# The third state pair's multiply moved from VectorE to ScalarE and GpSimd in a Mamba scan

**Trace summary.** One profiled execution on the slowest core, in us unless ns is written; L12 is line 12 of the kernel. 1 busy time (PEld: TensorE's weight loads), 2 busy tenths in 40 slices (PEclk: granted clock), 3 DMA queues, 4 the chain that ended last, 5 costly groups with the idle time before them and its releaser, 6 DMA issues.

```text
span 2373.0 us, 36116 instructions
## 1 busy us (share of the span) xinstructions
PE 2168.3 (91%) x13420; PEld 1159.6 (49%) x13420; DVE 1942.8 (82%) x2255; ACT 1354.9 (57%) x2968; POOL 1434.7 (60%) x714
## 2 busy tenths in 40 slices
PE   8999999999988888888888898888887899999999
PEld 5666665575533333333333333333332466666557
DVE  6666657647699999999999999999999666665674
ACT  4555553434566766767677676767665455555333
POOL 3333322213488989989898988989897243334130
PEclk9999999999999999999999999999998899999999
DMA  3000001000200000000000000000000000000000
GB/s 131 1 1 1 1 18 40 1 1 0 93 13 1 1 4 5 14 1 1 3 5 14 1 1 1 7 3 1 1 1 14 1 1 1 1 1 1 0 1 18
DMA packets 9402, 24.17 MB, mean 10 GB/s; under 512 B 1360, under 2 KB 5808, under 8 KB 8208
## 3 DMA queue, kind: packets, MB, share of 16 engines
q1 hardware_dynamic: 9232, 21.87, 2.5%
HBM read 20.82 MB, written 1.05 MB: 9 GB/s over the span
## 4 chain that ended last, share of the span: by engine, by line
PE 49%; DVE 30%; issue 18%; ACT 2%; POOL 1%; DMA 0%; DVEq 0%; POOLq 0%
DVE ps L1311 14%; DVE arena L1316 8%; PE ps L385 6%; PE ps L368 5%; PE ps L396 5%; PE ps L409 5%; PE ps L688 4%; PE ps L1068 3%; PE ps L1000 3%; PE ps L416 2%; PE ps L373 2%; PE ps L663 2%; DVE arena L757 2%; PE ps L650 2%; DVE arena L759 2%
## 5 line engine op out<-in xcount | busy, mean ns | idle before, releaser
L1424 POOL TENSOR_TENSOR arena<-arena 128x1280 f32<-128x1280 f32 x256 | 757.9, 2965 | 119.5 <-DVE arena L1316 119.5
L1316 DVE TENSOR_TENSOR_SCAN arena<-arena,ps 128x640 f32<-128x640 f32 x512 | 761.3, 1487 | 17.7
L1068 PE MATMUL ps<-arena,rep 32*128 32x320 f32 x2048 | 420.1, 486 | 149.6 <-DVE arena L1316 140.1
L1239 ACT ACTIVATE arena<-ps 128x638 f32<-128x638 f32 x512 | 358.5, 700 | 296.7 <-PE ps L1060 283.5
L603 POOL TENSOR_TENSOR arena<-arena 128x1024 f32<-128x1024 f32 x128 | 242.3, 1893 | 413.4 <-DVE arena L522 413.4
L1060 PE MATMUL ps<-arena,rate 32*128 32x320 f32 x2048 | 420.1, 487 | 0.0
L1311 DVE TENSOR_TENSOR ps<-ps,arena 128x640 f32<-128x640 f32 x512 | 415.1, 811 | 3.7 <-PE ps L1068 3.5
L483 ACT ACTIVATE arena<-ps,arena 128x256 f32<-128x256 f32 x512 | 235.5, 473 | 258.3 <-DVE arena L516 258.3
L291 DVE COPY arena<-ps 128x512 f32<-128x512 f32 x436 | 288.4, 684 | 111.7 <-PE ps L409 75.0
L1068 PEld LDWEIGHTS ps<-arena,rep 32*128 32x128 f32 x2048 | 156.3, 185 | 416.6 <-DVE arena L1316 339.4
L288 ACT ACTIVATE arena<-ps 128x512 f32<-128x512 f32 (+2 forms) x380 | 200.6, 530 | 220.5 <-PE ps L668 74.6
(11 more groups left out here) (167 smaller groups left out, 3364.0 us busy)
## 6 DMA issues: line engine op xcount, KB each, us to landing
bq<-in_bq SPq DMA_DIRECT2D x5, 1024.0 KB, 7.3
bo<-in_bo SPq DMA_DIRECT2D x3, 1024.0 KB, 13.6
m<-in_mtaps SPq DMA_DIRECT2D x4, 512.0 KB, 6.4
resid<-in_x SPq DMA_DIRECT2D x4, 256.0 KB, 4.2
wk<-in_wk SPq DMA_DIRECT2D x2, 512.0 KB, 4.3
wv<-in_wv SPq DMA_DIRECT2D x2, 512.0 KB, 7.2
wo<-in_wo SPq DMA_DIRECT2D x2, 512.0 KB, 8.3
wf<-in_wf SPq DMA_DIRECT2D x2, 512.0 KB, 9.2
```

The costliest lines, as they stand in the source:

```text
L1068: mm = nc.tensor.matmul(ps_u(n, k), rep[rows, q * 8:q * 8 + 8, :].rearrange("p e n -> p (e n)"), B["u"][rows, p, i, :], start=True, stop=True)
L1239: nc.scalar.activation(B["da"][:, n % DEEP, :, 1:SEQ], ps_dt_pair[:, :, 1:SEQ], ACT.Exp).then_inc(s["da"], 1)
L1316: nc.vector.tensor_tensor_scan(whole(B["h"], n % HDEEP), whole(B["da"], n % DEEP), ps_dbu(n), 0.0, ALU.mult, ALU.add).then_inc(s["h"], 1)
L1424: nc.gpsimd.tensor_tensor(both, both, B["csb"][:, p:p + 1, :].to_broadcast([P, 4, SEQ]), ALU.mult).then_inc(s["hc"], 2)
```

**Old kernel.**

| | before |
|---|---|
| device time, median of 3 (lowest, highest) | 2375.22 us (2374.37, 2375.26) |
| profiled execution: its time, its span | 2374.76 us, 2373.0 us |
| granted TensorE clock, mean | 0.988 |
| busy over the span: PE, DVE | 2168.3 us (91%), 1942.8 us (82%) |
| busy over the span: ACT, POOL | 1354.9 us (57%), 1434.7 us (60%) |
| span 1200 to 1400 us: PE, DVE, ACT, POOL | 174.65, 196.14, 134.75, 182.53 us |
| chain that ended last | PE 49%, DVE 30%, issue 18%, ACT 2%, POOL 1% |
| GpSimd's multiply by C, 128 x 1280, 256 times | 2965 ns each |

**Reference program.**

```python
for l in range(4):                                   # 4 layers, 8 sequences each
    x = rmsnorm(h, norm_w[l])
    ...                                              # xi, z, dt, Bm, Cm by projections and a convolution
    dA = exp(dt[..., None] * A)                      # 256 channels x 16 states
    dBu = dt[..., None] * Bm[:, :, None, :] * xi[..., None]
    def step(hs, t):
        da, dbu, c = t
        hs = da * hs + dbu
        return hs, einsum('bes,bs->be', hs, c)
    _, ys = scan(step, h0, (dA, dBu, Cm))
    h = h + (ys + xi * Dp) * silu(z) @ op_w.T
```

**Patch.** For state 2 of each sequence ScalarE copies the spread u from PSUM to SBUF (`ucopy`) and GpSimd multiplies it there by B (`apart`). The spread of u for state 3 is issued as soon as the copy is done, at the end of TensorE's state 2, into the banks that the copy emptied, and apart from the spread of dt for state 4. VectorE multiplies and scans state 3 first and then scans state 2 from SBUF. From state 3 on the parity of the PSUM banks is flipped, and so it is for the first states of every other sequence.

```diff
+APART = 2
...
+            B["apart"] = m1[:].rearrange("p h c -> p (h c)")[:, CONV * 2 * P + 2 * P:CONV * 2 * P + 2 * P + 2 * SEQ]
...
-        def ps_u(n, k):
-            return ps[:, 2 * (n % 2) + k, 0:SEQ]
+        def ps_at(n, g):
+            return 2 * ((n + g + (1 if n > APART else 0)) % 2)
+        def ps_u(n, g, k):
+            return ps[:, ps_at(n, g) + k, 0:SEQ]
...
@@ TensorE, burst
-                pe.wait_ge(s["h"], k + 3)
+                if n != APART + 1:
+                    pe.wait_ge(s["h"], k + {APART + 2: 2, APART + 3: 2}.get(n, 3))
...
-                spread_u(n, p)
+                if n != APART + 1:
+                    spread_u(n, g, p)
@@ TensorE, states, between back and front
+                    if g is not None and n == APART:
+                        pe.wait_ge(s["ucopy"], g + 1)
+                        spread_u(n + 1, g, p)
@@ ScalarE, decay
-                act.wait_ge(s["h"], k + 1)
+                act.wait_ge(s["h"], k + (2 if n == APART + DEEP else 1))
@@ ScalarE, states, before decay
+                    if g is not None and n == APART:
+                        act.wait_ge(s["ufull"], g * STATES + n + 1)
+                        act_copy(B["apart"].rearrange("p (k t) -> p k t", k=2), ps_u_pair(n, g)).then_inc(s["ucopy"], 1)
@@ VectorE: the multiply and scan as before are now scan(n, g, p)
+            def scan_apart(g):
+                dve.wait_ge(s["apart"], g + 1)
+                dve.wait_ge(s["da"], g * STATES + APART + 2)
+                dve.wait_ge(s["yfull"], g * 8 + (APART // 2 + 1))
+                nc.vector.tensor_tensor_scan(whole(B["h"], APART % HDEEP), whole(B["da"], APART % DEEP), B["apart"], 0.0, ALU.mult, ALU.add).then_inc(s["h"], 1)
...
+                        if n == APART:
+                            scan(n + 1, g, p)
+                        elif n == APART + 1:
+                            scan_apart(g)
+                        else:
+                            scan(n, g, p)
@@ GpSimd, states, before the multiply by C
+                        if n == APART - 1:
+                            pool.wait_ge(s["ucopy"], g + 1)
+                            pool.wait_ge(s["bev"], g + 1)
+                            apart = B["apart"].rearrange("p (k t) -> p k t", k=2)
+                            nc.gpsimd.tensor_tensor(apart, apart, B["bsb"][:, p, :].unsqueeze(1).to_broadcast([P, 2, SEQ]), ALU.mult).then_inc(s["apart"], 1)
```

More of the change, by code:

```diff
@@ L149, in program @@
                             "sq xw ms lnv rs hn conv cv xr xe xl xs xi z_full z zr ze zl zg zs xd_full x96 bfull bev cfull cev "
-                            "pick zdt_full abs relu er e w l v q s1 s2 dt u dtfull ufull da dbu h hc yfull yg o_full resid")
+                            "pick zdt_full abs relu er e w l v q s1 s2 dt u dtfull ufull ucopy da dbu apart h hc yfull yg o_full resid")
         fin = phase("fin", "sq ms lnv rs xn")
@@ L923, in program, with ps_u_pair, ps_dbu @@
         ALL = LAYERS * BATCH
-        def ps_u(n, k):
-            return ps[:, 2 * (n % 2) + k, 0:SEQ]
[L931 to L935, removed]
+        def ps_at(n, g):
+            return 2 * ((n + g + (1 if n > APART else 0)) % 2)
+        def ps_u(n, g, k):
+            return ps[:, ps_at(n, g) + k, 0:SEQ]
+        def ps_u_pair(n, g):
+            return ps[:, ps_at(n, g):ps_at(n, g) + 2, 0:SEQ]
+        def ps_dbu(n, g):
+            return ps[:, ps_at(n, g):ps_at(n, g) + 2, :].rearrange("p k c -> p (k c)")[:, 0:2 * SEQ]
         ps_dt = (ps[:, 4, 0:SEQ], ps[:, 5, 0:SEQ])
@@ L1061, in spread_dt, with spread_u @@
                 mm.then_inc(s["dtfull"], 1)
-            def spread_u(n, p):
+            def spread_u(n, g, p):
                 i, r, q = quarter(n)
@@ L1067, in spread_u @@
                     rows = rows_of(r + k)
-                    mm = nc.tensor.matmul(ps_u(n, k), rep[rows, q * 8:q * 8 + 8, :].rearrange("p e n -> p (e n)"), B["u"][rows, p, i, :], start=True, stop=True)
+                    mm = nc.tensor.matmul(ps_u(n, g, k), rep[rows, q * 8:q * 8 + 8, :].rearrange("p e n -> p (e n)"), B["u"][rows, p, i, :], start=True, stop=True)
                 mm.then_inc(s["ufull"], 1)
@@ L1293, in front, with scan @@
                     nc.vector.scalar_tensor_tensor(c, c, 0.0, cv, ALU.max, ALU.min).then_inc(s["s2"], 1)
+            def scan(n, g, p):
+                k = g * STATES + n
+                dve.wait_ge(s["ufull"], k + 1)
+                nc.vector.tensor_tensor(ps_dbu(n, g).rearrange("p (k t) -> p k t", k=2), ps_u_pair(n, g), B["bsb"][:, p, :].unsqueeze(1).to_broadcast([P, 2, SEQ]),
+                                        ALU.mult).then_inc(s["dbu"], 1)
+                dve.wait_ge(s["dbu"], g * (STATES - 1) + n + (0 if n > APART else 1))
+                dve.wait_ge(s["da"], k + 2)
+                dve.wait_ge(s["yfull"], g * 8 + (n // 2 + 1))
+                nc.vector.tensor_tensor_scan(whole(B["h"], n % HDEEP), whole(B["da"], n % DEEP), ps_dbu(n, g), 0.0, ALU.mult, ALU.add).then_inc(s["h"], 1)
+            def scan_apart(g):
[3 more added lines that the diff above has]
+                nc.vector.tensor_tensor_scan(whole(B["h"], APART % HDEEP), whole(B["da"], APART % DEEP), B["apart"], 0.0, ALU.mult, ALU.add).then_inc(s["h"], 1)
             def gate(i, g, p):
@@ L1306, in states @@
                     if g is not None:
-                        k = g * STATES + n
                         if n == 0:
                             dve.wait_ge(s["bev"], g + 1)
[L1310 to L1316, removed]
+                        if n == APART:
[4 more added lines that the diff above has]
+                            scan(n, g, p)
                         if n == 10:
```

**Effect.** Run time went up by 1.2%.

The changed kernel takes 2402.35 us (median of 4 runs, 2399.42 to 2402.69) against 2374.80 us before (4 runs, 2373.68 to 2375.26). The ratio is 1.0116, 95% interval 1.0104 to 1.0129: 27.5 us, or 1.2%, slower.

The account below looks back on a forecast made before the run. VectorE is nearly always busy, but TensorE's reduction was taken to set the gate, about 0.5 us later: 0.5 x 32 = +16 us. Predicted 2390 us, slower by 0.6%, range 2366 to 2402 us.

Parts of the forecast that it names:

- Where VectorE is the bound: Mamba stage: VectorE nearly always busy; one multiply of sixteen less saves at most 0.8 us a sequence, 25 us over 32.
- Where TensorE stands: Ahead of the gate: TensorE has 0.4 us slack, its reduction moves 0.9 us, the gate starts about 0.5 us later.
- The copy: ScalarE's copy of u, free to start at 1211.11, should cost 0.70 us, so the fourth spread starts near 1211.85.
- The split of the spreads: TensorE's spreads of u and dt run apart; four matmuls alone take no less than both together, adding about 0.7 us.
- The step that failed: VectorE's own order: it could have taken the gate near 1216.5, after the fourth multiply at 1212.7, 0.81 us and two scans.
- extra multiply: On GpSimd: about half of its 2.97 us one, falling where GpSimd waited for scans.

**Why the direction was right and the size was not.**

The change makes the kernel 27.5 us slower (1.2%), forecast were 15 us (0.6%); the measured 2402.35 us lie just above the range of 2366 to 2402 us.

**The main cause.** The gate that closes a sequence is a VectorE multiply. It needs TensorE's last reduction, and VectorE does it between its work for states 3 and 4 of the next sequence. The change makes it start 0.76 us later (7.41 instead of 6.65 us after the scan of state 0), and a sequence without a drop of TensorE's clock takes 38.37 instead of 37.62 us: 24 us over 32 sequences. Two things hold that gate back, and each alone costs most of it. TensorE's last reduction ends at 7.18 instead of 6.28 us, since it waits for ScalarE's copy and runs the spreads of u and dt one after the other. And the scan of state 2, which now reads both inputs from SBUF, ends at 7.49 us, since GpSimd's multiply by C holds it: 2.69 us instead of 1.49 us. With only that scan put back to reading PSUM the kernel stayed at 1.0119 of the time before. With only half of one convolution left out of TensorE's work ahead of the gate it stayed at 1.0109, though its reduction then ended at 6.33 us. With both it was at 0.9974.

**Where VectorE is the bound, right.** The forecast said that a state costs VectorE 0.81 us and 1.49 us and that one multiply less frees at most 0.8 us of a sequence. With the scan reading PSUM and half of the convolution left out, 0.39 us of it shows (37.23 against 37.62 us).

**Where TensorE stands, right.** The forecast gave the reduction 0.4 us of slack and moved its end by 0.9 us, to 7.16 us after the scan of state 0 (1217.3 against 1210.14). The trace has 7.18 us. The copy took 0.70 us as forecast. Only the slack was a little less than 0.4 us: where the gate waits for the reduction, it starts 0.07 us behind the reduction's end. Taken for itself this term has the forecast's size. With the scan reading PSUM, so that TensorE alone holds the gate back, the gate stood 0.60 us later than before the change and a sequence took 38.08 us, 0.46 us more, where 0.5 us was forecast.

**The split of the spreads, right.** Four row-tiled matmuls alone were said to take as long as eight, 0.7 us more in all. With the split alone in the kernel before, each half held TensorE 0.74 us, the reduction's end moved from 6.28 to 7.00 us and the kernel took 13 us more. The Trainium skill, TensorE: Matmul & The Clock Gate, "Part 3: Packing small matmuls — row/col tiling", says that small matmuls in different row groups run concurrently and that a pack spans about one matmul plus a few ns for each tile. By that, half a pack costs as much as a whole one, and this trace agrees: 0.74 us for a lone half, 0.75 us for the two together.

**The step that failed.** The forecast said that VectorE itself could have taken the gate near 1216.5, 6.4 us after the scan of state 0: the fourth multiply, then 0.81 us and two scans. That sized the scan of state 2, which the change makes read SBUF twice, by the scans that read PSUM. It took 2.69 us instead of 1.49 us, so VectorE is ready for the gate only at 7.41 us, later than TensorE, and sets it. That is worth 0.29 us of a sequence (38.37 us, against 38.08 us with that scan reading PSUM), 9 us over 32 sequences, of the 12.5 us by which the forecast was short; the rest is not settled (see below). The gate itself moves only 0.16 us between these two kernels; the other 0.13 us comes at VectorE's softplus operation (L1307) later in the sequence, behind which the next multiply starts 19.50 us after the gate with the scan from PSUM and 19.64 us after it with the change.

**GpSimd, wrong in its consequence.** Its extra multiply was said to fall where it waited for scans. It did, but it moved GpSimd's multiply by C from 2.4 to 3.2 us after the scan of state 0, over the start of the very scan that now needs SBUF twice (4.8 us). Unmoved it would, by an estimate from its 2.9 us, still have ended at 5.3 us, 0.5 us into that scan. That it is GpSimd's operation that holds the scan is shown by a run in which that multiply by C waited until the scan was done: the scan then took 1.47 us with both inputs still in SBUF. The kernel as a whole lost by it (2623.50 us, about 7 us a sequence), as GpSimd fell behind; 2.6 us of the 7 are VectorE's softplus operation, which GpSimd then held in 31 of 32 sequences. The Trainium skill, SBUF — State Buffer, "Who interferes with whom", says that a VectorE instruction with two SBUF inputs contends with a GpSimd instruction that reads SBUF, and that whoever issues first has the shared ports for its whole instruction. This case agrees: the scan from SBUF ended 1.34 us after GpSimd did, while a scan with one input in PSUM kept its 1.49 us beside the same operation.

**A sign that stood in the trace before.** VectorE's one other operation with all operands in SBUF in this stage, the minimum and maximum of the softplus (L1293), takes 0.83 us as a rule. In two of the 32 sequences GpSimd had started first, and there it took 3.4 us. In the one shown it ended at 671.65, and GpSimd was done at 670.97 (timeline of the kernel before); the other one took 40.76 us from gate to gate instead of 37.62.

```profile
668.09 2.88 POOL L1424 TENSOR_TENSOR arena<-arena 128x1280 f32<-128x1280 f32 x1
...
668.24 3.41 DVE L1293 SCALAR_TENSOR_TENSOR arena<-arena 128x640 f32<-128x640 f32 x1 [0.44 <-POOL arena L1394]
```

**What stays open.** The medians differ by 27.5 us, the profiled spans by 24.0. The profiled execution of the change was its fastest, 2399.42 us; the other three took 2402.25 to 2402.69 us. One more sequence in which GpSimd comes first at the softplus operation would be 3.1 us, but these three were not traced, and their granted clocks of 0.988 and 0.989 say nothing against it or for it. With the scan from PSUM an undisturbed sequence is 0.29 us shorter and the medians do not show that gain. Its four times rise as their granted clocks fall, from 0.986 to 0.983, which points at drops of TensorE's clock; why that kernel has more of them was not tried.

**What to carry to other kernels.**

Before work is moved off a saturated engine, list every chain that ends at the next point where that engine must wait for another: here TensorE's chain had 0.4 us of slack before the move, it and VectorE's chain both ended later after it, and shortening either alone gave back at most 0.29 of the 0.75 us a sequence. Look at where the moved operand lands: a VectorE operation that read PSUM and SBUF and now reads SBUF twice can be held for the rest of whatever GpSimd is doing, so put it where GpSimd is idle, or keep one input in PSUM. Splitting a pack of row-tiled matmuls can cost as much as adding one, here 0.74 us.

**What the runs showed of the hardware.**

- A VectorE scan of 640 columns took 1.46 to 1.49 us with one input in PSUM, GpSimd busy or not, and 1.47 us with both in SBUF and GpSimd idle; with GpSimd in the middle of a 2.9 us multiply in SBUF it ended about 1.35 us after that multiply in all 32 sequences. It goes the other way too: in the kernel before, GpSimd's multiply that starts 0.1 us after the SBUF operation of VectorE takes about 3.5 instead of 2.9 us.
- TensorE's granted clock fell to 0.50, the 1.2 GHz level, for stretches of about 3 us in the Mamba stage, and one of these stretches is shown here, with TensorE busy in 1.52 of the 2 us in which the clock fell. In the run with the scan from PSUM (windows: from:to and length in us, PE, PEld, DVE, ACT, POOL busy us with counts, TensorE clock, DMA share, GB/s):

```profile
872.00:874.00 2.00, 1.52 (x10) 0.92 (x11) 1.97 (x3) 0.61 (x1) 2.00 (x2) 0.87 0.00 0
874.00:875.00 1.00, 1.00 (x3) 0.39 (x2) 1.00 (x2) 0.09 (x1) 1.00 (x1) 0.50 0.00 0
875.00:876.00 1.00, 1.00 (x5) 0.52 (x8) 0.96 (x2) 0.00 (x0) 1.00 (x2) 0.50 0.06 16
876.00:877.00 1.00, 1.00 (x9) 0.17 (x2) 0.93 (x2) 0.00 (x1) 1.00 (x1) 0.55 0.00 0
877.00:878.00 1.00, 1.00 (x4) 0.52 (x4) 0.96 (x2) 0.70 (x1) 1.00 (x1) 1.00 0.00 0
```

  That sequence took 39.45 us instead of 38.08. In the kernel before such a sequence took 38.51 us instead of 37.62, with the split spreads alone 39.14 us instead of 37.90. It is not TensorE's slack at the gate alone that decides: with half of one convolution left out of the changed kernel, TensorE's reduction was done 1.08 us ahead of the gate, and such a sequence still took 39.78 us instead of 38.36.
